# A graph layer on one core: half-chunk layout, a new order of rounds, groups of five and a ring of ten chunks

## What was changed

- Chunks are laid out in halves: the projections of the first 256 slots go to partitions 0 to 63, those of the last 256 to partitions 64 to 127, source and destination side by side in the columns. The matmul against `dup`, which copied one onto the other's partitions, is gone. The running sum over edges becomes two scans of 256 columns over 64 partitions, a carry copied between them after each, and an addition; the last matmuls of the edge gradient take 64 rows each in place of 128.
- The order of a round is rewritten: second halves of E (projection, products, logits) run one round later, layer-norm tiles are spread singly between other work, P is cut finer. All transposes share three PSUM banks and all gradients three, in place of two pairs and one pair.
- Groups have 5 chunks in place of 7, the ring 10 in place of 11, the lag is 8 rounds in place of 9, x has 5 slots in place of 4. In the first eight rounds two dense steps are issued a round in place of four. Ring slots that are done serve as x slots at the end.
- Stores, their counting and loads become entries of the list. A chunk's scatter waits for one dense block less. The last block's store leaves out rows already stored, and half of its layer norm goes to DVE. The load of `dst` is issued ahead of other inputs, and the x loads follow all index loads.

```diff
-XSLOTS = 4
+XSLOTS = 5
...
-GC = 7
-GROUPS = CHUNKS // GC
+GC = 5
+GROUPS = -(-CHUNKS // GC)
 GT = GC * CT
 GS = GT * P
 KT = K * GT
-assert GROUPS * GC == CHUNKS and KT <= P
-RING = 11
-LAG = 9
+LAST_GT = (CHUNKS - (GROUPS - 1) * GC) * CT
+assert KT <= P
+RING = 10
+LAG = 8
 XSB = 3
 TURN = GT + 1
+EXTRA = RING // 2
...
+    def load():
+        j = done["loaded"]
+        if j < NBLOCKS and free_at and free_at[0][0] <= done["step"]:
+            slot = free_at.popleft()[1]
+            before, number = held.get(slot, (None, 0))
+            places[j] = (slot, number, before)
+            held[slot] = (j, number + 1)
+            order.append(("L", j))
+            done["loaded"] = j + 1
+
+    def normalise(n, engine="act"):
         for _ in range(n):
-            bm = next(dense, None)
-            if bm:
-                order.append(("D",) + bm)
-
+            if tiles:
+                b, t = tiles.popleft()
+                order.append(("R", b, t, engine))
+                if t == BT - 1:
+                    order.append(("S", b))
+                    free_at.append((done["step"] + 2, places[b][0]))
+                    stored_at.append(done["step"])
+
+    def raise_count():
+        k = done["raised"]
+        if k < len(stored_at) and stored_at[k] + 6 <= done["step"]:
+            order.append(("G", k))
+            done["raised"] = k + 1
...
+    def d(n=1, tiles_each=2):
+        for _ in range(n):
+            s = done["step"]
+            b, m = divmod(s, STEPS)
+            if s >= NSTEPS:
+                return
+            load()
+            if m == 3 and b:
+                order.append(("W", b - 1))
+                tiles.extend((b - 1, t) for t in range(BT))
+            order.append(("D", b, m))
+            done["step"] += 1
+            if m == 2 and b:
+                order.append(("V", b - 1))
+            normalise(tiles_each)
+            raise_count()
...
+    mid = []
+    for i in range(CHUNKS + LAG + 2):
+        p, z = i - LAG, i - 1
         if i % GC == 0 and i // GC < GROUPS:
             order.append(("N", i // GC))
-        if 0 <= p + 1 < CHUNKS:
+        if i >= 2 and ((i - 2) % GC == GC - 1 and i - 2 < CHUNKS or i - 2 == CHUNKS - 1):
+            g = (i - 2) // GC
+            mid = [[("M", g, 1), ("M", g, 2)], [], [("M", g, 3), ("M", g, 4)], [], [("M", g, 5), ("M", g, 6)],
+                   [("M", g, 7)], [("M", g, 8)], [], [("M", g, 9), ("M", g, 10)], [], [("M", g, 11), ("M", g, 12)], [],
+                   [("M", g, 13), ("T", g * GC)]]
+
+        def e(ph, c=i):
+            if 0 <= c < CHUNKS:
+                order.append(("E", c, ph))
+
+        def q(ph, c=p):
+            if 0 <= c < CHUNKS:
+                order.append(("P", c, ph))
+
+        def after():
+            normalise(1)
+            if mid:
+                order.extend(mid.pop(0))
+
+        def dense():
+            d(1, 0)
+
+        last = p - 1
+        q(0)
+        dense(); after(); q(11, last)
+        q(1); e(0); after(); q(12, last)
+        q(2); q(3); e(4, z); q(4)
+        if i >= LAG:
+            dense()
+        after(); q(13, last); e(5, z)
+        e(1); after(); q(5)
+        dense(); after(); q(6)
+        if (i + 1) % GC == 0 and (i + 1) // GC <= GROUPS:
+            order.append(("M", (i + 1) // GC - 1, 0))
+        e(2); after()
+        if 0 <= p + 1 < CHUNKS and (p + 1) % GC:
             order.append(("T", p + 1))
-        m()
-        e(0); m(); d(); q(0); m(); e(1); m(); e(2); m(); d(); q(1); m(); e(3); m(); e(4); m(2)
-        q(2); d(); m(); e(5); m(); q(3); d(); m(); e(6); m(); q(4); m(9); q(5)
-    while True:
-        n = len(order)
+        if i >= LAG:
+            dense()
+        after(); q(7); q(8); q(9)
+        e(6, z)
+        e(3); after(); q(10)
+        if CHUNKS - RING < p < CHUNKS and (p % 2 == 1 or p == CHUNKS - 1):
+            ring = (p % RING) // 2
+            free_at.append((done["step"], XSLOTS + ring))
+            held[XSLOTS + ring] = (("chunk", p), 0)
...
+    while done["step"] < NSTEPS:
         d()
-        if len(order) == n:
-            return order
-
-
-ORDER = schedule()
+    normalise(2 * BT)
+    order.append(("D", NBLOCKS, 0))
+    order.append(("V", NBLOCKS - 1))
+    order.append(("W", NBLOCKS - 1))
+    tiles.extend((NBLOCKS - 1, t) for t in range(BT))
+    for _ in range(BT // 2):
+        normalise(1)
+        normalise(1, "dve")
...
-        XT_BANK, Y_BANK, ET_BANK, Z_BANK, M_BANK = (0, 1), (2, 3), (4, 5), 6, 7
+        T_BANK, Y_BANK, Z_BANK, M_BANK = (0, 1, 5), (2, 3, 4), 6, 7
...
+                if isinstance(held, tuple):
+                    sp.wait_ge(y_ps, Y["P", held[1], 1] + 1)
+                elif held is not None:
+                    sp.wait_ge(out_done[s], 16 * (PLACES[held][1] + 1))
...
+                sp.dma_start(block_rows(out, b)[skip:P, :, :], x_rows(s)[skip:P, :, :]).then_inc(out_done[s], 16)
+
+            def raise_count(b):
+                s, number, _ = PLACES[b]
+                sp.wait_ge(out_done[s], 16 * (number + 1))
+                sp.sem_inc(dense_done, 1)
...
-                cols = slice(i * CHUNK, (i + 1) * CHUNK)
-                for a, rows in ((1, BC[par][0:F, :]), (2, BC[par][F:2 * F, :]), (0, Ac[par][0:F, :])):
-                    sp.dma_start(rows, tab[a, :, cols].unsqueeze(1).to_broadcast([K, R, CHUNK])).then_inc(tab_in[par], 16)
+                for a, rows in ((1, BC[par][:, 0, :]), (0, Ac[par][:, :]), (2, BC[par][:, 1, :])):
+                    for w in range(2):
+                        cols = slice(i * CHUNK + w * HC, i * CHUNK + (w + 1) * HC)
+                        sp.dma_start(rows[w * F:(w + 1) * F, :], tab[a, :, cols].unsqueeze(1).to_broadcast([K, R, HC])
+                                     ).then_inc(tab_in[par], 16)
...
             def x_transposes(b, m):
-                n = b * STEPS + m
+                n = T["D", b * STEPS + m]
+                s, number, _ = PLACES[b]
                 if m == 0:
-                    pe.wait_ge(x_in[b % XSLOTS], 16 * (b // XSLOTS + 1))
-                free(pe, xt_sb, n - 1)
+                    pe.wait_ge(x_in[s], 16 * (number + 1))
+                free(pe, t_sb, n - NT + 1)
                 for u in range(2):
                     for h in range(HALVES):
                         c = u * HALVES + h
-                        tr = pe.transpose(ps[XT_BANK[n % 2]][:, c * P:(c + 1) * P],
-                                          xs[b % XSLOTS][:, 2 * m + u, h * P:(h + 1) * P], ident[:, :])
-                tr.then_inc(xt_ps, 1)
+                        tr = pe.transpose(ps[T_BANK[n % NT]][:, c * P:(c + 1) * P],
+                                          x_rows(s)[:, 2 * m + u, h * P:(h + 1) * P], ident[:, :])
+                tr.then_inc(t_ps, 1)
...
-                            mm = pe.matmul(ps[Z_BANK][s * F:(s + 1) * F, :], U_sb[:, h, :],
-                                           xdT[:, r, h, :] if s else xsT[:, h, :], start=h == 0, stop=h == HALVES - 1)
+                            for w in range(2):
+                                cols = slice(w * HC, (w + 1) * HC)
+                                mm = pe.matmul(ps[Z_BANK][w * F:(w + 1) * F, s * HC:(s + 1) * HC], U_sb[:, h, :],
+                                               xdT[:, r, h, cols] if s else xsT[i % 2][:, h, cols],
+                                               start=h == 0, stop=h == HALVES - 1)
...
-                elif ph == 5:
-                    pe.wait_ge(z_sb, i + 1)
-                    pe.matmul(ps[Z_BANK][:, :], dup[F:2 * F, :], Zst[F:2 * F, r, :], start=True, stop=True).then_inc(zd_ps, 1)
...
             def edge_gradient(i, w):
                 y = Y["P", i, w]
-                if w == 0:
-                    pe.wait_ge(agg_done, i + 1)
-                free(pe, h_done, y - 1)
+                free(pe, h_done, y - NY + 1)
                 for u in range(2):
                     cols = slice((2 * w + u) * P, (2 * w + u + 1) * P)
-                    o = ps[Y_BANK[y % 2]][:, u * D:(u + 1) * D]
                     for h in range(HALVES):
-                        pe.matmul(o, xdT[:, i % RING, h, cols], Mh[:, h, :], start=h == 0, stop=False)
-                    mm = pe.matmul(o, agg[i % 2][:, cols], G2[:, :], start=False, stop=True)
-                mm.then_inc(y_ps, 1)
+                        pe.matmul(ps[Y_BANK[y % NY]][:, u * D:(u + 1) * D], xdT[:, i % RING, h, cols], Mh[:, h, :],
+                                  start=u + h == 0, stop=False)
+
+            def sums_gradient(i):
+                pe.wait_ge(agg_done, i + 1)
+                for u in range(2):
+                    for w in range(2):
+                        mm = pe.matmul(ps[Y_BANK[Y["P", i, w] % NY]][:, u * D:(u + 1) * D],
+                                       agg[i % 2][w * F:(w + 1) * F, u * P:(u + 1) * P],
+                                       G2[w * F:(w + 1) * F, :], start=False, stop=u == 1)
+                        if u == 1:
```

(198 more changed lines are left out.)

161 lines of the change are left out of this document (87 added, 74 removed).

## The program it belongs to

```python
ZU = einsum('nd,kdr->knr', x, U); zs, zd = ZU[:, src], ZU[:, dst]
logits = (zs * zd).sum(-1) / 4                     # per head and edge
alpha = softmax of logits over the edges of one dst
agg = segment_sum(alpha[..., None] * zs, dst)
ssa = einsum('k,knr,kdr->nd', softmax(head_w), agg, U)
Z_half = 0.5 * x + 0.5 * ssa
DZ = Z_half @ Dmat.T
grad = Z_half + 0.5 * ((Z_half - DZ @ Dmat) @ Dmat)
out = layernorm(x + relu(grad - 0.05))
```

## The kernel as it stood

| | |
|---|---|
| time, median of 3 runs | 1681.17 us (1680.24 to 1681.37) |
| the profiled execution | 1682.13 us, span 1680.3 us |
| busy, share of the span | PE 88%, PE weight load 70%, DVE 59%, ACT 54%, POOL 37% |
| mean granted TensorE clock | 0.966 of full speed |
| chain that ended last | PE 65%, ACT 12%, DMA 9%, DVE 8%, issue 5% |
| DMA traffic | 343.41 MB, mean 204 GB/s |

### Profiler output for the unedited kernel

How to read it: one execution, slowest core, us unless ns; L and a number is a source line. 1 busy time by engine, 2 the same in 40 slices (tenths; PEclk the granted TensorE clock), 3 DMA queues, 4 the chain that set the end, 5 groups by cost and what they waited for, 6 DMA issues and landing times.

```text
span 1680.3 us, 23905 instructions
## 1 busy us (share of the span) xinstructions
PE 1479.9 (88%) x7712; PEld 1182.5 (70%) x7712; DVE 990.7 (59%) x3157; ACT 900.3 (54%) x1856; POOL 629.3 (37%) x669
## 2 busy tenths in 40 slices
PE   5599989989998999899979989998889989998994
PEld 4486767766776677677767766776777777877883
DVE  6564455556555655655565555555777666665773
ACT  1066564545555555455555545554555666665774
POOL 6356431331333333233323332323344434446322
PEclk7799999989999999999999999998999999999997
DMA  4076645663565565466646554556677788888774
GB/s 132 1 259 218 215 157 169 194 193 134 191 194 171 187 190 195 140 198 195 194 140 201 190 187 162 188 176 199 206 253 235 271 285 296 317 320 299 291 277 157
DMA packets 83145, 343.41 MB, mean 204 GB/s; under 512 B 15970, under 2 KB 19769, under 8 KB 57933
## 3 DMA queue, kind: packets, MB, share of 16 engines
q1 hardware_dynamic: 49324, 247.87, 43.6%
q0 software_dynamic: 33696, 94.01, 17.0%
HBM read 195.17 MB, written 149.68 MB: 205 GB/s over the span
## 4 chain that ended last, share of the span: by engine, by line
PE 65%; ACT 12%; DMA 9%; DVE 8%; issue 5%; POOL 0%; SPq 0%; ACTq 0%; POOLq 0%
PE bank L566 27%; PE bank L611 10%; PE bank L556 8%; PE bank L589 6%; PE bank L612 5%; DMA out<-xs 4%; ACT XD L754 4%; DMA xs<-in_x 4%; PE bank L582 3%; ACT xs L709 3%; PE bank L594 3%; DVE stats L906 3%; ACT xdT L719 2%; ACT xsT L719 1%; ACT xT L695 1%
## 5 line engine op out<-in xcount | busy, mean ns | idle before, releaser
L566 PE MATMUL bank<-Md,xT 128*128 128x256 f32 x3136 | 763.7, 388 | 23.0 <-ACT xT L695 15.2
L566 PEld LDWEIGHTS bank<-Md,xT 128*128 128x128 f32 x3136 | 579.6, 195 | 94.0 <-ACT xT L695 22.1
L901 DVE SCALAR_TENSOR_TENSOR xs<-bank,xs 128x512 f32<-128x512 f32 x392 | 270.8, 691 | 399.9 <-PE bank L566 399.2
L695 ACT ACTIVATE xT<-bank 128x512 f32<-128x512 f32 x392 | 230.0, 589 | 335.3 <-PE bank L556 335.2
L709 ACT ACTIVATE xs<-xs,nmr,rstd 128x256 f32<-128x256 f32 x784 | 404.9, 593 | 1.3 <-DVE nmr L923 1.3
L479 POOL DMA_INDIRECT XD<-in_x,dst_idx x196 | 187.3, 956 | 561.0 <-DMA outc<-XD 512.8
L906 DVE BATCH_NORM_STATS2 stats<-xs 128x6 f32<-128x256 f32 x784 | 282.1, 402 | 0.0
L556 PE MATMUL bank<-ident,xs 128*128 128x128 f32 x1568 | 245.8, 281 | 25.2 <-DMA xs<-in_x 21.6
L556 PEld LDWEIGHTS bank<-ident,xs 128*128 128x128 f32 x1568 | 191.1, 144 | 98.7 <-issue 44.7
L472 POOL DMA_INDIRECT XS<-in_x,src_idx x196 | 185.9, 949 | 135.4 <-issue 57.6
L611 PE MATMUL bank<-Mh,xdT 128*128 128x256 f32 x784 | 206.3, 386 | 0.4 <-DVE agg L1013 0.4
(11 more groups left out here) (169 smaller groups left out, 1152.7 us busy)
## 6 DMA issues: line engine op xcount, KB each, us to landing
xs<-in_x SPq DMA_DIRECT2D x98, 1024.0 KB, 9.2
out<-xs SPq DMA_DIRECT2D x98, 1024.0 KB, 4.1
outc<-XD SPq DMA_DIRECT2D x38, 512.0 KB, 2.9
XS<-outc POOLq DMA_DIRECT2D x38, 512.0 KB, 5.6
BC<-tab SPq DMA_DIRECT2D x98, 128.0 KB
Ac<-tab SPq DMA_DIRECT2D x49, 128.0 KB
XS<-in_x,src_idx POOLq DMA_INDIRECT x196, 3.7
XD<-in_x,dst_idx POOLq DMA_INDIRECT x196, 5.6
```

The source lines that it names most:

```text
L566: mm = pe.matmul(ps[Y_BANK[y % 2]][:, u * D:(u + 1) * D], xT[n % XT][:, u, h, :], Md[:, h, :], start=h == 0, stop=h == HALVES - 1)
L695: act.activation(xT[n % XT][:, :, :, :].rearrange("p u h n -> p (u h n)"), ps[XT_BANK[n % 2]][:, :], ACT.Copy).then_inc(xt_sb, 1)
L901: dve.scalar_tensor_tensor(pair, ps[Y_BANK[y % 2]][:, :], ETA * LAM, pair, ALU.max, ALU.add).then_inc(h_done, 1)
```

## A guess before measuring

The prediction took TensorE to bound the kernel where the change acts, busy 182.80 of 200 us in full rounds. It summed 1681 - 50 - 25 - 60 - 20 = 1526, said as 1530 us, with a range of 1460 to 1610 us.

## On the chip

The kernel now needs 8.2% more time.

| | before | after |
|---|---|---|
| time, median of 4 | 1680.7 us (1678.58 to 1681.37) | 1822.66 us (1815.75 to 1825.42) |
| ratio, 95% interval | | 1.0821 (1.0786 to 1.0857) |
| span of the profiled execution | 1680.3 us | 1820.3 us |
| mean granted TensorE clock | 0.966 | 0.896 |

The kernel became slower by 142 us, where 151 us less were forecast. First the lines of after that answer to those shown of before. TensorE's groups by shape: the matmuls against `dup` are gone, and the last matmuls of the edge gradient, which waited for nothing, now idle 286.0 us for `agg`, the running sums from DVE.

What follows compares the result with a forecast made beforehand.

Steps and rivals of the forecast that it cites:

- the matmul against `dup`: In TensorE's work: this matmul, 55.0 us of records, goes away whole; 50 us taken as saved.
- row halves side by side: Last matmuls of the edge gradient, 116.6 us of records, pair on row halves: some 45 us go, 25 counted.
- gaps closed: TensorE's idle time in rounds, about 95 us: a third bank and the projection one round later save 60 us.
- start and end: At the kernel's two ends: an earlier index load and a shorter end, estimated to save 20 us together.
- The forecast's slow outcome: In 49 full rounds: banks, carry and queue stall TensorE 4 us more each, no gap closed; 1782 us, chance 0.09.
- The added vector work: On DVE in the rounds: about 1 us a round more, estimated to fit into DVE's idle time.
- only move steps: First eight rounds: fewer dense steps there only move steps of 2.17 us into the gapless end.

## Afterwards

### Why the prediction was wrong

**The main cause.** The rewritten order puts the loads of a chunk's softmax tables behind the store of a dense block in SyncE's list, late in the round before they are used. SyncE works its list in order and stood at that store until ScalarE's last layer-norm tile (tile ended at 613.71 us, store issued at 613.74, first load at 614.18); ScalarE had stood behind TensorE's projection, and the projection behind the sums that need the tables. This loop set a round: 25.77 us in place of 21.74 us, 193 us over 48 rounds, of which 68.5 us were won back by sums that start earlier. VectorE waited 346.9 us for the tables and TensorE 286.0 us for VectorE. With nothing but the loads moved to the head of the round (early tables, below) the changed kernel took 1529.04 us in place of 1822.66; moved by one entry, ahead of the store, 1542.45 us; and the kernel before, with its loads moved behind the round's fourth dense step, took 1800.96 us in place of 1679.63 us on that chip.

**The step that failed.** The forecast was 1530 us: 50 us less for the matmul against `dup`, 25 for row halves side by side, 60 for gaps closed, 20 for start and end. It took TensorE for the bound in the rounds ("So time is saved by taking work off TensorE or by closing its gaps") and took 60 of 95 us of idle time as closed. Busy shares of before cannot show a wait that the new order makes. In both orders the place of the table loads can be read: at the head of the round before, after the third dense step and its layer-norm tile now, with first use at the head of the next round. That lead was not looked at. TensorE over the 48 rounds from the first to the last sums, in the kernel before, in the changed kernel and in the changed kernel with early tables:

```profile
258.90:1302.50 1043.60, 940.69 (x4864) 736.70 (x4862) 619.53 (x1943) 545.95 (x1132) 350.71 (x372) 0.98 0.58 187
190.40:1427.40 1237.00, 948.66 (x5206) 749.40 (x5206) 665.56 (x2223) 559.91 (x1154) 379.55 (x405) 0.87 0.51 166
190.20:1126.80 936.60, 862.16 (x5193) 706.83 (x5194) 662.34 (x2223) 556.05 (x1146) 350.68 (x362) 0.96 0.64 207
```

In each line the second number is the length, the third TensorE's busy time, and the third from the end its granted clock. Its idle time did not fall by 60 us but rose from 102.9 to 288.3 us: 185.4 of the 193.4 us by which the rounds grew.

**The rival that came nearest.** The forecast's slow outcome, with a chance of 9%, was a stall of 4 us a round from the shared transpose banks, the carry between two scans and the one queue of loads, tables, stores and counts together: 1782 us. The size was about right: 185.4 us more idle time in 48 rounds is 3.9 us a round. Of the three causes the runs show the queue alone; banks and carry are unchanged with early tables, where 74.4 us stay idle. What this outcome left out is the clock (below): the work that was saved came back as slow running, and the kernel took 1822.66 us.

**The other terms.** With early tables the time of 1529.04 us meets the sum of 1526 us, but partly by luck. In the profiled execution, of 1536.7 us, TensorE's work in those rounds fell by 78.5 us (940.69 to 862.16), where 50 + 25 were counted. Its idle time fell by 28.5 us, where 60 were: 74.4 us are left, about as much as the 67.9 us that it waits for sums in the whole execution, most of it at the first chunk of a group, whose tables wait for the group's softmax. So the other gaps are nearly all closed. Start and end were 36.6 us shorter (600.1 against 636.7), where 20 were counted, and nothing for the two dense steps. The matmul against `dup` is gone whole. The row-half matmuls do run side by side: the records of a pair start 0.007 us apart, and pair follows pair after 0.216 us, which is what a single record of 128 rows took before. The Trainium skill, TensorEngine Tiling (Array Packing), section Theoretical Speedup, gives up to 2x for a contraction of 64 rows or less. Within the group the trace agrees; with its start and the change to the projection, four matmuls took 1.06 us with early tables (615.76 to 616.82) against four of 0.43 us before (602.55 to 602.98), 1.72 / 1.06 = 1.6, which saves 0.66 us a chunk or 32 us, where 25 were counted. The added vector work did fit: with early tables VectorE is busy 138.24 of 200 us and TensorE 184.70.

```profile
600.00:800.00 200.00, 184.70 (x1132) 151.65 (x1130) 138.24 (x467) 121.15 (x250) 78.27 (x80) 0.96 0.62 202
```

That the two dense steps "only move steps" held while the tables were late (1816.9 us with four, 1822.66 with two, their ranges overlapping). Without that stall two steps were worth 33 us (1529.04 against 1562.36), since GpSimd's scatters then end the kernel and the aggregating rounds begin earlier.

**The clock.** The stall cost more than its idle time. After a wait of 7.74 us the sums and the projection, 601.96 to 607.17, took 5.21 us at a granted clock of 0.55, near the lower of the two levels, 1.2 GHz; with early tables, at 1.00, the same work took 2.94 us (615.76 to 618.70).

```profile
601.83:607.20 5.37, 5.24 (x25) 2.89 (x25) 2.76 (x8) 0.00 (x0) 3.72 (x4) 0.55 0.24 71
```

```profile
615.70:618.70 3.00, 3.00 (x25) 1.74 (x24) 1.29 (x2) 0.01 (x1) 0.00 (x0) 1.00 1.01 297
```

So 2.3 us of this round is slow running after the wait. Over the 48 rounds TensorE was busy 948.66 us in the changed kernel and 862.16 us with early tables, for nearly the same number of records: 86.5 us, or 1.8 of the 6.3 us by which a round exceeds one with early tables ((1126.8 - 190.2) / 48 = 19.51 us).

The Trainium skill, DMA: Bandwidth & Descriptors, section Rules for kernel authors, says to issue a DMA early, compute, and wait on its semaphore late. The traces agree: 12.7 us from issue to use, with the loads ahead of the store, left no wait; 10.5 us (614.18 to 624.67) in the changed kernel ended in one of 7.28 us.

**The way of the loads, and what stays open.** Of those 10.5 us, 4.2 are the issue of six loads one after another and 6.3 the way to the last landing, with a 1 MB store ahead of them in the queue. By the packet records of the traces (the tables move in packets of 1 KB), the last table packet landed 9.2 us after the first issue, and 7.5 us after it where the loads follow the 512 KB spill in place of the store (medians of 38 chunks; the first of each group and one more are left out). So going behind the store makes some 1.6 us of the way, against a wait of some 7 us; by this estimate the late issue is the greater part. What three loads in place of six would save was not measured, nor what share the half layout has in the length of the loop: late tables cost the changed kernel 294 us, the kernel before only 121 us.

### What to carry to other kernels

When an order is rewritten, go through every load and note how far ahead of its use it stands in the issuing engine's list, and what that list waits for just before it; a store that waits for compute, ahead of a load that the same compute will need, closes a loop that no busy share shows. A change of 8% either way can sit in one entry of such a list, so a slow rewrite is read by its waits before its parts are judged: here the rewrite gained 9% with the entry moved. A part that makes no difference under such a stall may still be worth something without it, as the two dense steps were.

### What the runs showed of the hardware

The granted clock stood near half, behind TensorE's wait for the sums, in nearly every round of the changed kernel: in 47 of 49 chunks the sums, with the projection where one followed, ran at 0.50 to 0.66; with early tables this was so in 10 of 49. Over 200 us of rounds it was 0.87 on average, against 0.96 with early tables. Matmuls of 64 rows on two row halves and into different banks ran in pairs, 0.007 us apart, at twice the rate of 128-row ones, 1.6x with the start and end of a group of four. And the first packet of a 64 KB load issued behind a 1 MB store in the same queue moved 3.8 us after its issue, against 2.0 us behind a spill of 512 KB (medians of 38 chunks).
